# The order of the steps on all five engines laid out anew in an eight-core audio tower kernel

## What was changed

The five tables are replaced. The steps, their code, their tiles and their semaphores are the same, and so is every count except that of the `warm` products: with the table of before there are 273 in all, 168 of them ahead of `scores@0.0` and 105 near the end, and with the new one 298, 205 ahead of `scores@0.0` and 93 near the end. The order in which PSUM results take the three `g_bank` banks follows PE_STEPS and so changes with it. The new tables were found by a local search in which VectorE and GpSimd are never at work at the same time.

```diff
--- before.py
+++ after.py
...
 PE_STEPS = """
-warm@0.50 fold_heads@0.0 warm@0.5 xq@0 spread_bn@0 conv@0 fold_heads@0.1 xq@1 warm@0.10 conv@1 warm@0.6
-turn_head_peaks@0 warm@0.14 xt1@0 spread_heads@0 warm@0.10 z@0.0 turn_wo@0 warm@0.4 max@0.0 z@0.1 warm@0.4 max@0.1
-z@0.2 warm@0.4 max@0.2 fold_model@0 warm@0.11 max@0.3 warm@0.22 shift@0.0 max@0.4 warm@0.28 scores@0.0 max@0.5
-scores@0.1 max@0.6 z@0.3 max@0.7 scores@0.2 max@0.8 shift@0.1 xq@2 scores@0.3 max@0.9 ctx@0.0 max@0.10 scores@0.4
-xt1@1 turn_weight_peaks@0 max@0.11 scores@0.5 max@0.12 z@1.0 shift@0.2 scores@0.6 max@0.13 ctx@0.1 max@0.14
-scores@0.7 spread_weights@0 max@0.15 scores@0.8 ctx@0.2 max@1.0 scores@0.9 z@1.1 max@1.1 scores@0.10 shift@0.3
-max@1.2 scores@0.11 max@1.3 ctx@0.3 max@1.4 scores@0.12 ctx@0.4 scores@0.13 max@1.5 shift@1.0 z@1.2 scores@0.14
...
-vo@3.1 e1@0.1 vo@3.2 y@2.3 vo@3.3 e2@0.1 e1@0.2 xt4@1 warm@0.10 rh@1 e2@0.2 e1@1.0 rl@1 o@0.0 o@0.1 xt2@3 warm@0.10
-hid@3 o@0.2 warm@0.15 o@0.3 e2@1.0 warm@0.8 gate@3 e1@1.1 y@3.0 y@3.1 xt3@2 y@3.2 zl@2 y@3.3 vl@2 e2@1.1 e1@1.2
-lg@2.0 lg@2.1 e2@1.2 warm@0.7 lg@2.2 lg@2.3 o@1.0 av@2 xt3@3 o@1.1 zl@3 vl@3 warm@0.21 o@1.2 o@1.3 xt4@2 lg@3.0 rh@2
-lg@3.1 e1@2.0 lg@3.2 rl@2 lg@3.3 e1@2.1 av@3 e1@2.2 e2@2.0 e2@2.1 e2@2.2 warm@0.13 o@2.0 warm@0.8 xt4@3 o@2.1 rh@3
-o@2.2 e1@3.0 o@2.3 rl@3 e1@3.1 e2@3.0 e1@3.2 e2@3.1 e2@3.2 warm@0.13 o@3.0 o@3.1 o@3.2 o@3.3
+warm@0.63 xq@0 fold_heads@0.0 spread_bn@0 conv@0 fold_heads@0.1 xq@1 warm@0.22 conv@1 turn_head_peaks@0 warm@0.17
+xt1@0 spread_heads@0 turn_wo@0 warm@0.5 z@0.0 warm@0.10 max@0.0 warm@0.19 max@0.1 z@0.1 warm@0.12 max@0.2 warm@0.19
+max@0.3 fold_model@0 warm@0.15 shift@0.0 max@0.4 warm@0.23 max@0.5 scores@0.0 z@0.2 scores@0.1 max@0.6 max@0.7
+scores@0.2 max@0.8 shift@0.1 scores@0.3 xq@2 max@0.9 z@0.3 scores@0.4 max@0.10 ctx@0.0 max@0.11 scores@0.5 xt1@1
+turn_weight_peaks@0 max@0.12 scores@0.6 spread_weights@0 max@0.13 shift@0.2 scores@0.7 max@0.14 z@1.0 scores@0.8
+max@0.15 ctx@0.1 max@1.0 scores@0.9 ctx@0.2 scores@0.10 max@1.1 z@1.1 shift@0.3 scores@0.11 max@1.2 ctx@0.3 max@1.3
+scores@0.12 z@1.2 max@1.4 shift@1.0 scores@0.13 ctx@0.4 scores@0.14 max@1.5 ctx@0.5 scores@0.15 max@1.6 ctx@0.6
...
+e1@0.1 vo@3.3 e2@0.1 e1@0.2 xt4@1 warm@0.10 rh@1 e1@1.0 e2@0.2 rl@1 o@0.0 xt2@3 o@0.1 hid@3 o@0.2 warm@0.16 o@0.3
+e2@1.0 warm@0.17 gate@3 e1@1.1 y@3.0 xt3@2 y@3.1 y@3.2 zl@2 y@3.3 vl@2 e2@1.1 e1@1.2 lg@2.0 warm@0.7 e2@1.2 lg@2.1
+lg@2.2 lg@2.3 o@1.0 av@2 xt3@3 o@1.1 zl@3 vl@3 warm@0.17 o@1.2 o@1.3 xt4@2 lg@3.0 lg@3.1 rh@2 e1@2.0 lg@3.2 rl@2
+lg@3.3 e1@2.1 av@3 e1@2.2 e2@2.0 e2@2.1 e2@2.2 warm@0.13 o@2.0 xt4@3 o@2.1 rh@3 e1@3.0 o@2.2 o@2.3 rl@3 e1@3.1
+e2@3.0 e1@3.2 e2@3.1 e2@3.2 warm@0.13 o@3.0 o@3.1 o@3.2 o@3.3
 """
 DVE_STEPS = """
-heads_first@0.0 heads_first@0.1 kernel_signs@0 signs@0 conv@0 moments1@0 centre1@0 heads_peak@0 parts1@0
...
-max@0.4 weight_peaks@0 max@0.5 max@0.6 max@0.7 shift@0.1 max@0.8 centre1@1 max@0.9 parts1@1 max@0.10 weight_tops@0
-max@0.11 shift@0.2 max@0.12 max@0.13 max@0.14 max@0.15 weight_scales@0 max@1.0 shift@0.3 max@1.1 max@1.2 max@1.3
-shift@1.0 max@1.4 max@1.5 max@1.6 causal_scales@0 max@1.7 max@1.8 shift@1.1 max@1.9 max@1.10 sums@0 vo@0.0 max@1.11
...
-max@3.4 av@0 max@3.5 gate@1 shift@3.0 max@3.6 gate_end@1 max@3.7 max@3.8 y@1.0 moments4@0 max@3.9 shift@3.1 y@1.1
-y@1.2 max@3.10 max@3.11 y@1.3 centre4@0 shift@3.2 parts4@0 sums@2 moments3@1 vo@2.0 centre3@1 max@3.12 vo@2.1
-parts3@1 vo@2.2 max@3.13 vo@2.3 max@3.14 moments2@2 max@3.15 centre2@2 rl@0 shift@3.3 zl@1 parts2@2 lg@1.0 route@0
-lg@1.1 lg@1.2 lg@1.3 route_end@0 hid@2 av@1 moments4@1 centre4@1 gate@2 gate_end@2 y@2.0 y@2.1 y@2.2 sums@3 parts4@1
...
+heads_first@0.0 heads_first@0.1 signs@0 kernel_signs@0 conv@0 moments1@0 centre1@0 heads_peak@0 parts1@0
...
+max@0.4 weight_peaks@0 max@0.5 max@0.6 max@0.7 shift@0.1 max@0.8 max@0.9 centre1@1 max@0.10 parts1@1 max@0.11
+shift@0.2 weight_tops@0 max@0.12 max@0.13 max@0.14 max@0.15 shift@0.3 weight_scales@0 max@1.0 max@1.1 max@1.2
+max@1.3 shift@1.0 max@1.4 max@1.5 max@1.6 causal_scales@0 max@1.7 max@1.8 shift@1.1 max@1.9 sums@0 vo@0.0 vo@0.1
...
+max@3.3 hid@1 max@3.4 av@0 max@3.5 shift@3.0 gate@1 gate_end@1 max@3.6 y@1.0 moments4@0 max@3.7 y@1.1 y@1.2
+shift@3.1 max@3.8 max@3.9 y@1.3 centre4@0 max@3.10 parts4@0 moments3@1 max@3.11 shift@3.2 centre3@1 parts3@1 sums@2
+vo@2.0 max@3.12 vo@2.1 vo@2.2 max@3.13 vo@2.3 max@3.14 max@3.15 rl@0 moments2@2 centre2@2 shift@3.3 zl@1 lg@1.0
+parts2@2 route@0 lg@1.1 lg@1.2 lg@1.3 route_end@0 hid@2 av@1 moments4@1 centre4@1 gate@2 gate_end@2 y@2.0 parts4@1
...
 POOL_STEPS = """
-signs@1 root1@0 signs@2 z_low@0.0 z_low@0.1 consts@0 root1@1 z_low@0.2 vo_first@0 signs@3 z_low@0.3 split_rows@0
-z_low@1.0 split_mixture@0 z_low@1.1 split_weights@0 z_low@1.2 vo@0.0 vo@0.1 vo@0.2 vo@0.3 root2@0 root1@2 z_low@1.3
-y@0.0 y@0.1 z_low@2.0 y@0.2 y@0.3 z_low@2.1 root3@0 vo@1.0 z_low@2.2 vo@1.1 vo@1.2 vo@1.3 root2@1 root1@3 z_low@2.3
-z_low@3.0 z_low@3.1 y@1.0 z_low@3.2 root4@0 y@1.1 y@1.2 y@1.3 root3@1 vo@2.0 vo@2.1 vo@2.2 vo@2.3 z_low@3.3 root2@2
-root4@1 y@2.0 y@2.1 y@2.2 vo@3.0 vo@3.2 y@2.3 root2@3 o@0.0 o@0.1 o@0.2 root3@2 y@3.0 y@3.2 o@0.3 root3@3 o@1.0
+signs@1 root1@0 z_low@0.0 consts@0 root1@1 vo_first@0 z_low@0.1 signs@2 z_low@0.2 z_low@0.3 split_rows@0 z_low@1.0
+z_low@1.1 split_mixture@0 z_low@1.2 split_weights@0 signs@3 vo@0.0 vo@0.1 vo@0.2 vo@0.3 z_low@1.3 root2@0 root1@2
+z_low@2.0 z_low@2.1 y@0.0 y@0.1 y@0.2 z_low@2.2 y@0.3 root3@0 vo@1.0 vo@1.1 vo@1.2 vo@1.3 z_low@2.3 root2@1 root1@3
+z_low@3.0 z_low@3.1 z_low@3.2 y@1.0 y@1.1 y@1.2 root4@0 y@1.3 root3@1 vo@2.0 vo@2.1 vo@2.2 vo@2.3 root2@2 z_low@3.3
+root4@1 y@2.0 y@2.1 vo@3.0 y@2.2 vo@3.2 y@2.3 root2@3 o@0.0 root3@2 o@0.1 o@0.2 y@3.0 y@3.2 o@0.3 root3@3 o@1.0
 """
 SP_STEPS = """
-shift@0.0 shift@0.1 shift@0.2 shift@0.3 sums@0.0 shift@1.0 sums@0.1 sums@0.2 sums@0.3 rows@0 shift@1.1 shift@1.2
...
+shift@0.0 shift@0.1 shift@0.2 sums@0.0 shift@0.3 shift@1.0 sums@0.1 rows@0 sums@0.2 sums@0.3 shift@1.1 shift@1.2
...
 """
```

More of the change, by code:

```diff
@@ L94 @@
-scores@0.7 spread_weights@0 max@0.15 scores@0.8 ctx@0.2 max@1.0 scores@0.9 z@1.1 max@1.1 scores@0.10 shift@0.3
-max@1.2 scores@0.11 max@1.3 ctx@0.3 max@1.4 scores@0.12 ctx@0.4 scores@0.13 max@1.5 shift@1.0 z@1.2 scores@0.14
-max@1.6 ctx@0.5 max@1.7 scores@0.15 ctx@0.6 scores@1.0 max@1.8 ctx@0.7 scores@1.1 max@1.9 z@1.3 max@1.10 scores@1.2
-shift@1.1 sums@0 vo@0.0 max@1.11 scores@1.3 vo@0.1 vo@0.2 scores@1.4 max@1.12 shift@1.2 vo@0.3 scores@1.5 max@1.13
-ctx@1.0 scores@1.6 ctx@1.1 scores@1.7 conv@2 xt2@0 scores@1.8 hid@0 max@1.14 xq@3 ctx@1.2 scores@1.9 max@1.15
@@ L99 @@
[L99 to L108, removed]
@@ L109 @@
-ctx@3.2 scores@3.10 ctx@3.3 scores@3.11 lg@1.0 shift@3.3 ctx@3.4 lg@1.1 xt2@2 lg@1.2 scores@3.12 ctx@3.5 scores@3.13
-lg@1.3 hid@2 av@1 scores@3.14 e1@0.0 ctx@3.6 gate@2 scores@3.15 y@2.0 ctx@3.7 y@2.1 y@2.2 sums@3 e2@0.0 vo@3.0
-vo@3.1 e1@0.1 vo@3.2 y@2.3 vo@3.3 e2@0.1 e1@0.2 xt4@1 warm@0.10 rh@1 e2@0.2 e1@1.0 rl@1 o@0.0 o@0.1 xt2@3 warm@0.10
-hid@3 o@0.2 warm@0.15 o@0.3 e2@1.0 warm@0.8 gate@3 e1@1.1 y@3.0 y@3.1 xt3@2 y@3.2 zl@2 y@3.3 vl@2 e2@1.1 e1@1.2
-lg@2.0 lg@2.1 e2@1.2 warm@0.7 lg@2.2 lg@2.3 o@1.0 av@2 xt3@3 o@1.1 zl@3 vl@3 warm@0.21 o@1.2 o@1.3 xt4@2 lg@3.0 rh@2
@@ new lines @@
+scores@0.2 max@0.8 shift@0.1 scores@0.3 xq@2 max@0.9 z@0.3 scores@0.4 max@0.10 ctx@0.0 max@0.11 scores@0.5 xt1@1
+turn_weight_peaks@0 max@0.12 scores@0.6 spread_weights@0 max@0.13 shift@0.2 scores@0.7 max@0.14 z@1.0 scores@0.8
+max@0.15 ctx@0.1 max@1.0 scores@0.9 ctx@0.2 scores@0.10 max@1.1 z@1.1 shift@0.3 scores@0.11 max@1.2 ctx@0.3 max@1.3
+scores@0.12 z@1.2 max@1.4 shift@1.0 scores@0.13 ctx@0.4 scores@0.14 max@1.5 ctx@0.5 scores@0.15 max@1.6 ctx@0.6
+max@1.7 scores@1.0 ctx@0.7 max@1.8 scores@1.1 z@1.3 shift@1.1 max@1.9 scores@1.2 sums@0 vo@0.0 vo@0.1 max@1.10
@@ new lines @@
+scores@1.3 vo@0.2 max@1.11 scores@1.4 vo@0.3 max@1.12 scores@1.5 conv@2 max@1.13 shift@1.2 scores@1.6 ctx@1.0
+scores@1.7 ctx@1.1 xt2@0 scores@1.8 max@1.14 hid@0 xq@3 scores@1.9 ctx@1.2 ctx@1.3 xt1@2 gate@0 scores@1.10 max@1.15
+ctx@1.4 z@2.0 z@2.1 scores@1.11 max@2.0 shift@1.3 y@0.0 max@2.1 ctx@1.5 scores@1.12 max@2.2 y@0.1 max@2.3
+scores@1.13 y@0.2 z@2.2 shift@2.0 scores@1.14 max@2.4 ctx@1.6 max@2.5 scores@1.15 y@0.3 max@2.6 scores@2.0 ctx@1.7
+scores@2.1 max@2.7 z@2.3 scores@2.2 max@2.8 shift@2.1 sums@1 vo@1.0 vo@1.1 scores@2.3 max@2.9 xt3@0 vo@1.2 vo@1.3
@@ new lines @@
+max@2.10 scores@2.4 ctx@2.0 max@2.11 scores@2.5 zl@0 conv@3 shift@2.2 max@2.12 scores@2.6 ctx@2.1 scores@2.7
+max@2.13 ctx@2.2 vl@0 scores@2.8 ctx@2.3 scores@2.9 max@2.14 xt1@3 lg@0.0 xt2@1 scores@2.10 max@2.15 z@3.0 ctx@2.4
+shift@2.3 max@3.0 scores@2.11 lg@0.1 lg@0.2 z@3.1 max@3.1 scores@2.12 hid@1 lg@0.3 max@3.2 ctx@2.5 scores@2.13
+max@3.3 z@3.2 av@0 max@3.4 scores@2.14 ctx@2.6 max@3.5 gate@1 y@1.0 shift@3.0 scores@2.15 max@3.6 y@1.1 max@3.7
+scores@3.0 y@1.2 z@3.3 scores@3.1 max@3.8 ctx@2.7 max@3.9 scores@3.2 shift@3.1 y@1.3 max@3.10 scores@3.3 ctx@3.0
@@ new lines @@
```

(41 more changed lines are left out.)

21 lines of the change are left out of this document (19 added, 2 removed).

## The computation

```python
# x (32, 512, 128); T = 510 after the convolution, D = 64
h = L0_tok_ref(x)                 # 3-tap convolution of sign(x) with sign(kernel), batch norm
h = h + L0_attn_ref(layernorm(h)) # 8 heads, rank 32: softmax(q k^T / 8) @ x, then VO per head, summed
h = h + L0_ffn_ref(layernorm(h))  # gelu(x W1 + b1), 8 experts, the top one times its probability
h = h + L1_attn_ref(layernorm(h)) # relu(masked q k^T) / row number @ v @ Wo^T
h = h + L1_ffn_ref(layernorm(h))  # router, 6 experts of three layers, the top two are mixed
```

## Baseline

| | before |
|---|---|
| median of 3 runs | 302.66 us (300.68 to 339.95) |
| the profiled execution's own time | 301.09 us |
| its span (slowest core, core 6) | 299.4 us; the eight cores 294.8 to 299.4 |
| mean granted clock of the cores | 0.978 to 0.995 of full speed |
| busy, share of the span: PE, DVE, ACT, POOL | 91%, 75%, 55%, 47% |
| chain that ended last, by engine | PE 62%, DVE 24%, POOL 5%, issue 4%, ACT 2%, DMA 2% |

### Profiler output for the unedited kernel

One profiled execution on the slowest core, in us unless ns is written; L12 is line 12 of the kernel. 1 busy time (PEld: TensorE's weight loads), 2 busy tenths in 40 slices (PEclk: granted clock), 3 DMA queues, 4 the chain that ended last, 5 costly groups with the idle time before them and its releaser, 6 DMA issues.

```text
span 299.4 us, 5647 instructions; the slowest of 8 cores (294.8 to 299.4 us)
## 1 busy us (share of the span) xinstructions
...
## 2 busy tenths in 40 slices
...
DMA packets 4276, 4.04 MB, mean 13 GB/s; under 512 B 3128, under 2 KB 3448, under 8 KB 4120
## 3 DMA queue, kind: packets, MB, share of 16 engines
...
q10 hardware_dynamic: 128, 0.20, 0.3%
...
## 4 chain that ended last, share of the span: by engine, by line
PE 62%; DVE 24%; POOL 5%; issue 4%; ACT 2%; DMA 2%; ACTq 0%; POOLq 0%; DVEq 0%
PE g_bank L1304 25%; PE c_bank L1474 15%; PE s_bank L1457 11%; DVE neg_max L1098 8%; PE m_bank L1304 6%; DMA attn_in<-attn_pack 2%; POOL vo_tmp L723 1%; DVE o_tmp L1265 1%; DVE hid_lo L1146 1%; DVE ln_stats L1037 1%; PE s_bank L1304 1%; PE s_bank L1326 1%; DVE part_sum L1132 1%; DVE row_scale L1026 1%; ACT xq_t L786 1%
## 5 line engine op out<-in xcount | busy, mean ns | idle before, releaser
L834 ACT ACTIVATE probs<-s_bank,exp_scale 128x512 f32<-128x512 f32 x128 | 81.8, 684 | 44.9 <-PE s_bank L1457 44.4
L1098 DVE TENSOR_REDUCE neg_max<-m_bank 128x2 f32<-128x1020 f32 x64 | 78.0, 1219 | 28.3 <-PE m_bank L1304 28.0
L1474 PE MATMUL c_bank<-probs,xn 128*64 128x512 f32 (+1 forms) x256 | 62.0, 605 | 0.0
L1457 PE MATMUL s_bank<-z_all,xt 64*128 64x512 f16 x384 | 52.3, 378 | 3.3 <-ACT probs L834 3.2
L701 POOL TENSOR_TENSOR ln_r<-ln_var,minus_half 128x4 f32<-128x4 f32 x16 | 17.5, 1095 | 37.8 <-DVE ln_var L1042 37.6
L1304 PE MATMUL m_bank<-xt,z_all 64*128 64x510 f16 x128 | 24.7, 382 | 7.7 <-DVE neg_max L1098 7.3
L1457 PEld LDWEIGHTS s_bank<-z_all,xt 64*128 64x128 f16 x384 | 15.4, 94 | 32.4 <-ACT probs L834 12.8
L1474 PEld LDWEIGHTS c_bank<-probs,xn 128*64 128x64 f32 (+1 forms) x256 | 15.5, 136 | 30.0 <-issue 29.4
L723 POOL TENSOR_TENSOR y_tmp<-y_tmp 128x256 f32<-128x256 f32 x14 | 10.3, 737 | 39.1 <-DVE y_tmp L1179 39.1
L717 POOL TENSOR_TENSOR z_all<-z_whole,z_all 128x512 f16<-128x512 f32 x16 | 19.2, 1201 | 17.6 <-ACT z_whole L809 17.6
L1326 PE MATMUL s_bank<-idb 128*128 128x128 bf16 x273 | 22.6, 245 | 1.6 <-POOL idb L616 1.6
...
## 6 DMA issues: line engine op xcount, KB each, us to landing
...
z_all<-shift_rows SPq DMA_DIRECT2D x16, 2.0 KB
sum_rows<-context SPq DMA_DIRECT2D x16, 4.0 KB
...
```

What stands on the lines that cost most here:

```text
L834: a.activation(probs[m % PROBS][:], s_bank[m % 2][:], ACT.Exp, scale=exp_scale[:, h:h + 1]).then_inc(probs_ready.sem, 1)
L1098: v.tensor_reduce(neg_max[:].rearrange("p (q s t) -> p q s t", q=PAIRS, s=2)[:, p, :, t], m_pair[:, :, 0:T], axis=AX, op=ALU.max, negate=T ...
L1457: last = t_.matmul(s_bank[s][:], xt1[b % 2][half(s), x_part, columns(j)], z_all[half(s), p, z_part, :], start=n == 0, stop=n == 2, skip_gr ...
L1474: last = t_.matmul(c_bank[s * D:(s + 1) * D, :], xn1[b % 2][0:keys, j, :], probs[(2 * (NB * p + j) + s) % PROBS][0:keys, :], start=j == 0, ...
```

## A guess before measuring

The prediction took TensorE to bound the kernel. Its terms, -0.8 for the signs, +0.8 and -0.5 for warm products, -1.4 for the orders, summed to -1.9 us from 302.66, giving 300.8 us, range 296.5 to 304.5 us.

## On the chip

New time over old: 0.9905, so faster.

| | before | after |
|---|---|---|
| median | 301.94 us (18 runs) | 298.94 us (18 runs) |
| ratio, 95% interval | | 0.9905, 0.9881 to 0.9928 |
| profiled execution, its own time | 301.09 us | 300.61 us |
| its span, slowest core | 299.4 us (core 6) | 298.8 us (core 2) |
| spans of the eight cores, one execution | 294.8 to 299.4 us | 293.2 to 298.8 us |

The medians are over all runs; ratios and means of cores leave out the executions in a slower state, one of the 18 of each kernel here.

What follows compares the result with a forecast made beforehand.

Steps and rivals of the forecast that it cites:

- Nothing to gain where TensorE is busy for 49.84 of 50 us: Between 150 and 200 us TensorE is busy for 49.84 of 50 us; an order removing no product can gain nothing.
- The turning of sequence 0's signs ahead of the fold, 0.8 us: At about 10 us: turning the signs before the heads' first fold, 1.10 us on the chain, saves 0.8 us if x has landed.
- 37 more warm products at the front, 0.106 us each, 0.8 us lost: Ahead of the first scores: 3.9 us more TensorE time, mostly in waits it has anyway; 0.8 us of delay charged.
- 12 fewer near the end, 0.5 us: Near the end: 12 fewer warm products take 1.3 us away, of which 0.5 us is credited.
- Orders of VectorE and GpSimd that fit, 1.4 us between 60 and 100 us: Between 60 and 100 us: better-fitting orders save about a third of TensorE's 4.25 us idle time, 1.4 us.
- That VectorE and GpSimd hold each other up: Condition of the 1.4 us term, left possible by the mean of 1201 ns for z_all's subtraction on GpSimd.
- The rival in the forecast: Tables fit durations the chip lacks; three or four late steps stall TensorE 1 to 2 us each mid-kernel: about 308 us.

## Afterwards

### Why the prediction came out right, and where its steps did not

The forecast was 300.8 us, a gain of 1.9 us from 302.66, in a range of 296.5 to 304.5 us. The kernel took 298.94 us, 3.0 us less than the kernel before beside it (ratio 0.9905, 0.9881 to 0.9928). The way and the rough size were right, but in a range of 8 us two errors of about 0.8 us each, one in either direction, did not show, and what the low clock did early on was in no term of the sum.

**The main cause, shown:** a better fit of the orders of the engines behind scores@0.5 (a step of sequence 0, at 42 to 44 us) takes waits from TensorE, which bounds the kernel there. With the new tables in that part alone, and the old front, the kernel took 299.47 us, ratio 0.9919, and the mean core 294.7 us, as with all of the change (294.8; before 297.4). On core 0 of before and core 6 of after, neither of them low in it, the part from scores@0.5 to scores@3.15 (the last `scores` step, at 214 us) takes 170.4 us for 172.6; it holds no warm product, so its 2.2 us are the orders' alone. The part behind it takes 79.3 for 80.0. Behind scores@0.5 TensorE's wait for the maxima fell from 3.9 to 1.6 us. That it is a fit of orders and no property of one table is shown by three runs. The new order of TensorE and VectorE in one stretch alone made it 0.5 us longer; with ScalarE's order there as well it was 0.5 us shorter. The new kernel with two GpSimd steps put back behind two others lost 1.2 us on a like core, because ScalarE waited 1.8 us for one of them.

Point by point:

- *Nothing to gain where TensorE is busy for 49.84 of 50 us.* Held. From scores@2.15 to scores@3.15 (168 to 215 us) the new order gains 0.2 us; between 150 and 200 us TensorE is now at 49.95 of 50 us.
- *The turning of sequence 0's signs ahead of the fold, 0.8 us.* Missed. The first reduction of a maximum begins at 19.5 to 19.6 us on the two cores of before that were not low ahead of it, and at 19.3 to 20.0 us on five such cores of after. The condition, that x has landed, was met: it had at 4.1 us (before, core 0) and 4.3 us (after, core 6). But VectorE makes the signs only behind its copies for the fold, from 7.12 and 7.29 us on, and so the turning began at 7.67 us behind the fold and at 7.85 us ahead of it, the latter after 0.38 us of waiting for VectorE. Before, core 0, then after, core 6:

```profile
7.12 0.41 DVE L1078 TENSOR_SCALAR x_sign<-x_in 128x512 bf16<-128x512 f32 x1
7.67 0.38 PE L1380 MATMUL g_bank<-idb,x_sign 128*128 128x128 bf16 x4
```

```profile
7.29 0.41 DVE L1078 TENSOR_SCALAR x_sign<-x_in 128x512 bf16<-128x512 f32 x1
7.85 0.38 PE L1380 MATMUL g_bank<-idb,x_sign 128*128 128x128 bf16 x4 [0.38 <-DVE x_sign L1078]
```

- *37 more warm products at the front, 0.106 us each, 0.8 us lost.* The size was off and the mechanism another. The 0.106 us was read from a stretch at the low level, 1.2 GHz: on core 6 of after, at full clock, 22 take 1.39 us, 0.063 each. What costs more is a new low stretch. All eight cores of after have a stretch of 6.8 us at the low level, 1.2 GHz, that begins between 33 and 41 us; no core of before has it, and none of the kernel with the old front and the new rest. Core 6 of after (busy us by engine, then the granted clock):

```profile
33.00:37.00 4.00, 2.71 (x11) 0.67 (x11) 2.67 (x4) 1.16 (x3) 2.20 (x2) 0.56 0.00 0
37.00:41.00 4.00, 3.80 (x20) 1.07 (x20) 2.05 (x3) 1.93 (x5) 0.00 (x0) 0.59 0.02 5
```

  With it scores@0.5 comes 1.4 us later than on core 0 of before. The way from the first maximum to scores@0.5 takes 22.6 us there and 24.0 us on core 6 of after; on two cores of the kernel with the new front and the old tail, where the stretch lasted 3.4 us, it took 23.1 and 23.2 us. So the longer stretch goes with 0.8 to 0.9 us of the 1.4. Against this, the low stretch that starts at 9 to 13 us is seen on 3 of 8 cores where it was on 6, and putting 25 of the warm products early into the old kernel alone gained 0.34% (0.9966, 0.9939 to 0.9993). The two about cancel: the slowest core averages 297.0 us with all of the new tables and 297.3 with the old front and the rest new. Those 25 did not bring the stretch at 33 us into the old kernel; whether the other 12 or the order does was not tried.
- *12 fewer near the end, 0.5 us.* The size held. The part behind scores@3.15 is 0.8 us shorter on cores that are not low in it. With the old order and the old counts put back from xt4@1 on, 0.5 of it was lost; TensorE was then idle there as long as in the new kernel (8.40 for 8.38 us) and busy 0.5 us longer, while its other products took 65.69 us in both. No run changed these counts alone. But cores 0 and 4 of after were low at 270 us, and core 0 then took 82.5 us for 79.3. The new counts are not needed for that: three cores of the old kernel with only a stretch near 90 us re-ordered were low at 274 to 275 us.
- *Orders of VectorE and GpSimd that fit, 1.4 us between 60 and 100 us.* This term was too small. On the slowest cores TensorE's idle time there fell by 2.1 us, half of the 4.25 and not a third. And the window was too narrow: the orders gained 2.2 us between scores@0.5 and scores@3.15, 1.0 of it before 68 us.
- *That VectorE and GpSimd hold each other up.* I named the mean of 1201 ns of z_all's subtraction on GpSimd as a possible sign of it. It is one, and it hides most of the matter. In before, core 0, 14 of the 16 subtractions take 1.15 to 1.17 us; the other two take 1576 and 1426 ns, each started while VectorE was making ln_parts, the split result of a layer norm. In after all 16 take 1.15 to 1.17 us. The first of the two:

```profile
40.03 0.68 DVE L1072 TENSOR_TENSOR ln_parts<-xn,ln_parts 128x504 f16<-128x504 f32 x1
40.16 1.58 POOL L717 TENSOR_TENSOR z_all<-z_whole,z_all 128x512 f16<-128x512 f32 x1 [1.48 <-ACT z_whole L809]
```

  The hold falls on VectorE too, on single short operations. In before, core 0:

```profile
174.39 1.16 POOL L717 TENSOR_TENSOR z_all<-z_whole,z_all 128x512 f16<-128x512 f32 x1
174.70 0.87 DVE L1109 TENSOR_SCALAR shift<-neg_max 128x8 f16<-128x8 f32 x1
```

  Of the 16 shifts of this shape 12 take 159 to 172 ns and four 578, 652, 873 and 968 ns; each of the four ends within 0.03 us of the end of a GpSimd operation, this one with the subtraction. Measured against the same operation with nothing of GpSimd beside it, 18 VectorE operations in before are over 90 ns longer, 5.9 us in sum (14 and 4.8 us of it behind scores@0.5), and 10 in after, 2.2 us, all behind it. Yet the reduction of the maxima takes 1219 ns with GpSimd at work or not, and the two engines are at work together for 108 us of before and 103 of after, so they do not exclude each other as a rule, as the search that found the tables took them to do. The Trainium skill, GPSIMD Engine Reference, Specifications, says that the SBUF interfaces are shared and that contention arises with VectorE instructions in a 2-port mode or with two SBUF inputs. The trace agrees for hid_lo and ln_parts, which have two SBUF inputs and are stretched or hold up the subtraction, and for the reductions, which read PSUM and are not. The shift has one SBUF input, and no view here shows its mode, so for it the reason stays open.

  How much of the 3.0 us behind scores@0.5 is owed to the 2.6 us of stretching that went there is open. Some of it is on TensorE's path: in before a hid_lo of 961 ns for 751 stands in the chain of operations that TensorE waits 0.99 us for at 243 us. With GpSimd's old table under the other new ones 4.4 us of stretching was there again and the gain was gone, but waits for late results came with it. The kernel with one stretch re-ordered on three engines gained 0.5 us with as many stretched operations behind scores@0.5 as before (14), and the one with two GpSimd steps moved lost 1.2 us with about as few as after (11). No run took away the stretching alone.

The rival in the forecast, late steps that stall TensorE in the middle at 308 us, did not come with the tables as a set. Mixed tables go that way, if not that far: with GpSimd's old table under the other new ones the gain was gone, 302.27 us.
